# A four-layer graph network on one core: edges counted with two destinations per column, smaller first loads, score spreads by transposes, norms in pieces

## What was changed

- Counting: the one-hot has 128 columns, for the destination modulo 128, with weight 1 or 4096 (half of that for steps of -1 and 1), so that one product per chunk serves both destination tiles. Half the chunks go to each half of the PSUM bank. VectorE unpacks both counts afterwards, with rounding by addition of a large constant.
- Loads: x comes in three column pieces, the first issued by ScalarE's queue; the first weight blocks are issued between them. The first product waits for each part separately. x is transposed between its blocks, and four chunks instead of nine stand ahead of it.
- Spreads of scores go through a transpose instead of a product with the identity; the first spread comes two blocks later.
- Norms: VectorE adds epsilon (before: GpSimd); the scaled rows are written, and in the last layer transposed and copied, in two pieces each; the output is stored in three pieces.

The new constants, layout and loops, cut:

```diff
     KU = KD // 2
     UNIT = KU * D
     SLOTS, RAWS = 4, 3
-    ONEHOTS = 6
...
-    stepped = [c for c in range(LEAD) if c % 3 < 2]
-    for k, steps_here in enumerate((2, 3, 3, 3, 3)):
-        stepped.extend(behind[k][:steps_here])
+    ONEHOTS = 8
+    EARLY, PER_BLOCK = 4, 6
...
+    stepped = [c for c in range(EARLY) if c % 2 == 0]
+    for k in range(KD):
+        stepped.extend(behind[k][:4])
...
+    PACK, ROUND = 4096, 1.5 * 2 ** 23
+    GROUP = EC // 2
+    assert GROUP * P * PACK < 2 ** 24 and GROUP * P < PACK - 1
...
         misc_ps = ctx.enter_context(nc.psum_tensor("misc_ps", [P, BANK], F32))
-        CLEARED, WARM_SCORES, WARM_TURN, WARM_NORM = 4, 2, 3, 6
...
-            for k in range(KD):
+            def load_block(k):
                 sp.dma_start(w_raw[:, k // KU, k % KU * D:(k % KU + 1) * D], l0_w1[k * P:(k + 1) * P, 0:D])\
                     .then_inc(block_landed[k], 16)
+            def load_x(p):
+                cols = slice(2 * p * P, 2 * (p + 1) * P)
+                sp.dma_start(x_nat[:, :, cols], x.rearrange("(t p) n -> p t n", p=P)[:, :, cols])\
+                    .then_inc(x_landed[p], 16)
+            load_block(0)
+            sp.dma_start(edge_i[:, 0, :], dst.rearrange("(p c) -> p c", p=P)).then_inc(edges_landed, 16)
+            load_block(1)
+            load_x(1)
+            load_block(2)
+            load_block(3)
+            load_x(2)
+            load_block(4)
+            load_block(5)
...
-                sp.wait_ge(x_ready, T * 3 + t + 1)
-                sp.dma_start(out[t * P:(t + 1) * P, :], x_nat[:, t, :]).then_inc(stored, 16)
-            sp.wait_ge(stored, 16 * T)
+            for n, (t, q, size) in enumerate(outputs):
+                sp.wait_ge(x_ready, T * 3 + n + 1)
+                sp.dma_start(out[t * P:(t + 1) * P, q:q + size], x_nat[:, t, q:q + size]).then_inc(stored, 16)
+            sp.wait_ge(stored, 16 * len(outputs))
         @block.scalar
         def _(act):
+            cols = slice(0, 2 * P)
+            act.dma_start(x_nat[:, :, cols], x.rearrange("(t p) n -> p t n", p=P)[:, :, cols]).then_inc(x_landed[0], 16)
...
                     if c >= ONEHOTS:
                         act.wait_ge(onehot_used, c - ONEHOTS + 1)
-                    act.activation(onehot[:, c % ONEHOTS, 1, :], iota_b[:, :], ACT.Sign,
+                    act.activation(step[:, c % ONEHOTS, :], iota_b[:, :], ACT.Sign,
                                    bias=step_bias[:, c:c + 1]).then_inc(step_ready, 1)
...
-            act.wait_ge(edges_ready, 2)
-            steps(c for c in stepped if c < LEAD)
+            act.wait_ge(edges_ready, 1)
+            steps(c for c in stepped if c < EARLY)
+            high_block(0)
             xt_high(0, 0, heads_ps)
-            high_block(0)
+            high_block(1)
             steps(c for c in stepped if c in behind[0])
-            high_block(1)
+            high_block(2)
             xt_high(0, 1, heads_ps)
-            high_block(2)
             steps(c for c in stepped if c in behind[1])
             high_block(3)
             xt_high(0, 2, heads_ps)
...
             def rstd_of(l):
                 for t in range(T):
-                    pool.wait_ge(var_ready, T * l + t + 1)
-                    pool.tensor_scalar(var_eps[:, t:t + 1], mean_var[:, t, 1:2], LN_EPS, None, ALU.add)\
-                        .then_inc(eps_added, 1)
...
+                dve.wait_ge(var_ready, T * l + t + 1)
+                dve.tensor_scalar(var_eps[:, t:t + 1], mean_var[:, t, 1:2], LN_EPS, None, ALU.add).then_inc(eps_added, 1)
             def normalise(l, t):
                 dve.wait_ge(rstd_ready, T * l + t + 1)
...
-            def onehots(c):
+            def read_edges():
+                dve.wait_ge(edges_landed, 32)
+                dve.tensor_scalar(step_bias[:, :], edge_i[:, 1, :], -1.0, 0.5, ALU.mult, ALU.add).then_inc(edges_ready, 1)
+                dve.tensor_scalar(edge_high[:, :], edge_i[:, 0, :], float(P), None, ALU.is_ge).then_inc(edges_ready, 1)
+                dve.tensor_copy(edge_f[:, :], edge_i[:, 1, :])
+                dve.wait_ge(edges_ready, 2)
+                dve.scalar_tensor_tensor(edge_low[:, :], edge_high[:, :], float(-P), edge_i[:, 0, :], ALU.mult, ALU.add)
+                dve.tensor_scalar(weight_half[:, :], edge_high[:, :], (PACK - 1) / 2, 0.5, ALU.mult, ALU.add)
+                dve.tensor_scalar(weight_one[:, :], edge_high[:, :], PACK - 1.0, 1.0, ALU.mult, ALU.add)\
+                    .then_inc(edges_ready, 1)
+                dve.wait_ge(edges_ready, 3)
+            def make_onehot(c):
                 if c >= ONEHOTS:
                     dve.wait_ge(onehot_used, c - ONEHOTS + 1)
-                if c in stepped:
-                    dve.tensor_scalar(onehot[:, c % ONEHOTS, 0, :], iota_b[:, :], edge_f[:, 0, c:c + 1], 0.5,
-                                      ALU.is_equal, ALU.mult).then_inc(onehot_ready, 1)
-                else:
-                    dve.tensor_scalar(onehot[:, c % ONEHOTS, 0, :], iota_b[:, :], edge_f[:, 0, c:c + 1], None,
-                                      ALU.is_equal)
-                    dve.tensor_scalar(onehot[:, c % ONEHOTS, 1, :], iota_b[:, :], edge_f[:, 1, c:c + 1], 0.5,
-                                      ALU.is_ge, ALU.subtract).then_inc(onehot_ready, 1)
+                weight = weight_half if c in stepped else weight_one
+                ins = dve.tensor_scalar(onehot[:, c % ONEHOTS, :], iota_b[:, 0:P], edge_low[:, c:c + 1],
...
-                dve.tensor_tensor(count[:, :, 1:N], upto[:, :, 1:N], reach[:, :, 0:N - 1], ALU.subtract)
-                dve.tensor_tensor(count[:, :, 0:1], upto[:, :, 0:1], reach[:, :, N - 1:N], ALU.add)\
+                dve.scalar_tensor_tensor(packed[:, :, 1:N], upto[:, :, 1:N], center, reach[:, :, 0:N - 1],
+                                         ALU.add, ALU.subtract)
+                dve.scalar_tensor_tensor(packed[:, :, 0:1], upto[:, :, 0:1], center, reach[:, :, N - 1:N],
+                                         ALU.add, ALU.add).then_inc(packed_taken, 1)
+                dve.wait_ge(packed_taken, 1)
+                dve.tensor_scalar(high[:, :, :], packed[:, :, :], 1.0 / PACK, ROUND, ALU.mult, ALU.add)\
+                    .then_inc(packed_taken, 1)
...
+                dve.wait_ge(packed_taken, 2)
+                dve.scalar_tensor_tensor(count[:, 1, :], high[:, 0, :], -2 * ROUND, high[:, 1, :], ALU.add, ALU.add)\
+                    .then_inc(packed_taken, 1)
+                dve.wait_ge(packed_taken, 3)
+                dve.scalar_tensor_tensor(count[:, 0, :], count[:, 1, :], float(-PACK), packed[:, 0, :], ALU.mult, ALU.add)\
+                    .then_inc(packed_taken, 1)
+                dve.wait_ge(packed_taken, 4)
+                dve.scalar_tensor_tensor(count[:, 0, :], count[:, 0, :], -2 * center, packed[:, 1, :], ALU.add, ALU.add)\
                     .then_inc(count_ready, 1)
                 dve.wait_ge(count_ready, 1)
...
                 def scaled_norm(t):
                     dve.wait_ge(rstd_ready, T * l + t + 1)
-                    dve.tensor_scalar(x_nat[:, t, :], whole(t), mean_var[:, t, 0:1], rstd[:, t:t + 1],
-                                      ALU.subtract, ALU.mult).then_inc(x_ready, 1)
+                    split = BANK if l else 2 * P
+                    for cols, signal in ((slice(0, split), x_begun), (slice(split, D), x_ready)):
+                        dve.tensor_scalar(x_nat[:, t, cols], whole(t)[:, cols], mean_var[:, t, 0:1], rstd[:, t:t + 1],
+                                          ALU.subtract, ALU.mult).then_inc(signal, 1)
                 for t in range(T):
                     for c in range(2):
...
             dve.wait_ge(iota_ready, 1)
             dve.tensor_copy(iota_b[:, :], iota_i[:, :])
-            dve.wait_ge(edges_landed, 32)
-            dve.tensor_copy(edge_f[:, :, :], edge_i[:, :, :]).then_inc(edges_ready, 1)
-            dve.wait_ge(edges_ready, 1)
-            dve.tensor_scalar(step_bias[:, :], edge_f[:, 1, :], -1.0, 0.5, ALU.mult, ALU.add).then_inc(edges_ready, 1)
-            for c in range(LEAD):
-                onehots(c)
+            read_edges()
+            for c in range(EARLY):
+                make_onehot(c)
+            low_block(0)
             xt_low(0, 0, heads_ps)
             for k in range(KD):
-                low_block(k)
-                if k in (1, 3):
-                    xt_low(0, (k + 1) // 2, heads_ps)
+                if k < KD - 1:
+                    low_block(k + 1)
+                if k < XP - 1:
+                    xt_low(0, k + 1, heads_ps)
                 for c in behind[k]:
-                    onehots(c)
+                    make_onehot(c)
             low_half(2)
             biases()
             low_half(3)
...
                 add3(1, t)
                 variance(3, t)
-            for t in range(T):
-                normalise(3, t)
+            for t, q, size in outputs:
+                dve.wait_ge(rstd_ready, T * 3 + t + 1)
```

(141 more changed lines are left out.)

## What the kernel has to compute

```python
def gat(x, W, a_s, a_d, b):                    # per head: h is 256 x width
    h = x @ W
    e = leaky_relu((h @ a_s)[src] + (h @ a_d)[dst], 0.2)
    e = exp(e - segment_max(e, dst)[dst])
    alpha = e / (segment_sum(e, dst)[dst] + 1e-16)
    return segment_sum(h[src] * alpha, dst) + b

x = layernorm(x + gat(elu(gat8(x, W1)), W2))   # layer 0: 8 heads of 768, then one of 768
x = layernorm(x + gcn(x, W))                   # layer 1: degree-normalised sum of x @ W
x = layernorm(x + gat(elu(gat4(x, W1)), W2))   # layer 2: 4 heads of 512, then one of 768
x = layernorm(x + relu(gat12(x, W) + x @ Wres))  # layer 3: 12 heads of 64
```

## The kernel as it stood

| what | before |
|---|---|
| measured time, median of 3 (lowest to highest) | 433.28 us (433.09 to 434.04) |
| profiled execution, its own time | 433.22 us |
| its span in the trace | 431.4 us |
| TensorE matmul busy | 413.5 us, 96% |
| VectorE busy | 334.6 us, 78% |
| ScalarE busy | 251.6 us, 58% |
| chain that ended last, by engine | PE 87%, DVE 7%, ACT 3%, issue 1%, POOL 1% |
| mean granted TensorE clock | 0.991 |
| HBM read | 65.94 MB |

### Its profile

One profiled execution on the slowest core, in us unless ns is written; L12 is line 12 of the kernel. 1 busy time (PEld: TensorE's weight loads), 2 busy tenths in 40 slices (PEclk: granted clock), 3 DMA queues, 4 the chain that ended last, 5 costly groups with the idle time before them and its releaser, 6 DMA issues.

```text
span 431.4 us, 6508 instructions
## 1 busy us (share of the span) xinstructions
PE 413.5 (96%) x2473; PEld 360.5 (84%) x2473; DVE 334.6 (78%) x716; ACT 251.6 (58%) x389; POOL 11.1 (3%) x29
## 2 busy tenths in 40 slices
PE   7999999999999999999999999999999999999990
PEld 5888888888989889889898986887888888868890
DVE  5889898797786797797887467687597995585886
ACT  6685875853845656646657444314767884236962
POOL 1000000000000000000000000102000000000001
PEclk9999999999999999999999999999999999999996
DMA  8967758547357277175383223245457540000001
GB/s 296 366 204 257 253 206 294 186 130 275 108 195 242 79 267 243 57 262 196 109 258 120 74 76 120 74 146 180 154 177 200 183 157 2 0 2 0 2 0 74
DMA packets 25279, 67.15 MB, mean 156 GB/s; under 512 B 2144, under 2 KB 2208, under 8 KB 25248
## 3 DMA queue, kind: packets, MB, share of 16 engines
q1 hardware_dynamic: 25104, 66.71, 46.2%
q10 hardware_dynamic: 144, 0.02, 0.0%
HBM read 65.94 MB, written 0.79 MB: 155 GB/s over the span
## 4 chain that ended last, share of the span: by engine, by line
PE 87%; DVE 7%; ACT 3%; issue 1%; POOL 1%; DMA 0%; POOLq 0%; DVEq 0%; ACTq 0%
PE heads_ps L1425 27%; PE acc_ps L1455 26%; PE heads_ps L1540 12%; PE acc_ps L1480 4%; PE acc_ps L1425 3%; PE heads_ps L1595 2%; PE heads_ps L1824 2%; PE misc_ps L1569 2%; PE misc_ps L1487 2%; PE misc_ps L1510 1%; PE acc_ps L1712 1%; POOL rstd L833 1%; PE acc_ps L1487 1%; PE heads_ps L1802 1%; DVE w_lo L859 1%
## 5 line engine op out<-in xcount | busy, mean ns | idle before, releaser
L859 DVE TENSOR_TENSOR w_lo<-w_raw,w_hi 128x2304 fp32r<-128x2304 f32 (+1 forms) x48 | 109.4, 2287 | 19.0 <-ACT w_hi L539 19.0
L539 ACT ACTIVATE w_hi<-w_raw 128x2304 fp32r<-128x2304 f32 (+1 forms) x48 | 91.3, 1909 | 17.9 <-PE heads_ps L1425 13.5
L1425 PE MATMUL heads_ps<-w_hi,xt_hi 128*128 128x512 f32 x216 | 63.5, 357 | 0.0
L1425 PE MATMUL heads_ps<-w_hi,xt_lo 128*128 128x512 f32 x216 | 62.1, 350 | 0.0
L1425 PE MATMUL heads_ps<-w_lo,xt_hi 128*128 128x512 f32 x216 | 61.6, 348 | 0.0
L1455 PE MATMUL acc_ps<-w_hi,z_hi 128*128 128x512 f32 x216 | 47.4, 341 | 0.0
L1455 PE MATMUL acc_ps<-w_lo,z_hi 128*128 128x512 f32 x216 | 46.5, 337 | 0.0
L981 DVE SCALAR_TENSOR_TENSOR z<-heads_ps,bias_one,z 128x256 f32<-128x256 f32 x64 | 27.7, 478 | 24.2 <-ACT z L600 24.2
L1455 PE MATMUL acc_ps<-w_hi,z_lo 128*128 128x512 f32 x216 | 46.4, 337 | 0.0
L1455 PEld LDWEIGHTS acc_ps<-w_lo,z_hi 128*128 128x128 f32 x216 | 36.8, 188 | 4.8
L1455 PEld LDWEIGHTS acc_ps<-w_hi,z_lo 128*128 128x128 f32 x216 | 36.8, 188 | 4.8
(11 more groups left out here) (211 smaller groups left out, 675.3 us busy)
## 6 DMA issues: line engine op xcount, KB each, us to landing
w_raw<-in_L_gnn_W SPq DMA_DIRECT2D x32, 1152.0 KB, 5.6
w_raw<-in_L_gnn_W SPq DMA_DIRECT2D x16, 768.0 KB, 4.4
homes<-in_L_gnn_a_src SPq DMA_DIRECT2D x9, 384.0 KB, 5.0
homes<-in_L_gnn_a_dst SPq DMA_DIRECT2D x9, 384.0 KB, 6.4
w_raw<-in_L_gnn_W SPq DMA_DIRECT2D x6, 384.0 KB, 6.1
xb<-in_L_gnn_b SPq DMA_DIRECT2D x6, 384.0 KB, 5.4
homes<-in_L_gnn_att_src SPq DMA_DIRECT2D x4, 256.0 KB, 4.3
homes<-in_L_gnn_att_dst SPq DMA_DIRECT2D x4, 256.0 KB, 5.5
```

The source lines that it names most:

```text
L539: act.activation(w_hi[:, u % SLOTS, 0:size], w_raw[:, u % RAWS, 0:size], ACT.Copy).then_inc(split_hi, 1)
L859: dve.tensor_tensor(w_lo[:, j, 0:size], w_raw[:, u % RAWS, 0:size], w_hi[:, j, 0:size].bitcast(F32), ALU.subtract).then_inc(split_lo, 1)
L1425: ins = pe.matmul(to[:, q:q + size], x_part[:, k, tile_k], w_part[:, o + q:o + q + size], start=opens and not (shared and t == 1 and n == ...
```

## Measured

The kernel now needs 1.2% more time.

The kernel became slower: 438.48 us median (437.01 to 439.47), against 433.18 us (432.80 to 434.04) for the kernel before (the three runs above and a fourth); ratio 1.0117, 95% interval 1.0083 to 1.0150. The profiled execution took 438.13 us, with a span of 436.2 us (before 431.4 us).

A forecast was written before the change was run, and what follows sets the result against it. The prediction took TensorE, holding 87% of the chain that ended last, as the bound. Its terms, 3.7 - 0.4 + 3.0 + 1.2 + 0.8 + 0.3 = 8.6 us saved, gave 424.7 us, range 422.3 to 428.3.

The forecast's parts named there:

- The start of the second product: Layer 0: first product starting sooner and cheaper counts, less later x transposes, bring the second product 3.7 us earlier than 29.34 us.
- first product at 8.34 us, forecast 7: Kernel start: first product begins on high parts alone at about 7 us instead of 9.43 us, 2.4 us earlier.
- The unpacking: VectorE's unpacking of counts, about 2 us longer, is covered by the later first spread, leaving perhaps 0.4 us wait.
- The spreads of scores as transposes: Two-column spreads done as two transposes take 0.22 instead of 0.44 us; fourteen on the chain save 3.0 us.
- Layer 3's spreads: Four spreads of 0.89 us on layer 3's chain are halved; 1.2 us of 1.8 us counted, VectorE and ScalarE sharing the limit.
- The norms: Adding epsilon on VectorE instead of GpSimd saves 0.8 us at two or three chain places; scaling in pieces saves 0.3 us.
- the scaling in pieces: In the norms, scaling both tiles takes 1.09 us; done in pieces, TensorE starts perhaps 0.3 us sooner.
- the strongest way to no gain: TensorE waits 2 us more at the first attention, saved spread time becomes waits for VectorE; time 434.5 us.

## Review

### Why the prediction was wrong

The forecast was 424.7 us (422.3 to 428.3), faster by 8.6 us; measured were 438.48 us, slower by 5.3 us. The terms of the forecast add up; what failed above all is the first of them, an earlier start of the second product.

**The main cause is a ring of waits in the first two blocks of the first product.** A block is the twelve products of one weight block; a one-hot is the row that VectorE makes for each edge, with which TensorE counts the edges; the low part of x is what VectorE takes from a piece of x once TensorE has transposed it and ScalarE has copied the high part. The change put the transposes of the second and third x piece behind whole blocks of the product on TensorE, and left VectorE taking the low part of that piece ahead of the one-hots for the very counts that stand behind the transposes. So VectorE stood for 7.5 us at the low part, and TensorE then waited for one-hots; the blocks came every 7.9 and 7.4 us instead of every 3.2 us. With nothing changed but VectorE making the one-hots first, the kernel took 430.79 us: the ring, with the lower clock that came with it, costs 7.7 us and turns a gain of 0.6% into a loss of 1.2%. With the transposes put back ahead of the product instead, which opens the ring from TensorE's side, it took 433.98 us.

Point by point:

- *The start of the second product, forecast 3.7 us earlier: this step failed.* It came 7.2 us later (36.33 against 29.18 us). The forecast added up TensorE's own instructions between the blocks and took for granted that VectorE would have the one-hots ready. The sizes in that sum were right where nothing waited: six count instructions took 0.67 us, four transposes 0.45 us. What was not followed was VectorE's program order, though it stands in the diff: the low part of the next piece, then the one-hots.
- *The clock was not in the sum.* Under the ring, the second and third block took 3.44 and 3.20 us for twelve products that take 2.1 us at full pace, and were granted 0.56 and 0.61 after stretches in which TensorE was busy for half of the time. By these lengths the lower clock is some 2.4 us of the ring's 7.7 us, an estimate. With VectorE's order mended the clock read 1.00 there and the two blocks took 2.2 us each, so it was a consequence of the wait. Products of zeros in the waits left the second block at 3.47 us and brought only the third to 2.17 us (437.65 us, 0.8 us less, with overlapping intervals). The Trainium skill ("TensorE: Matmul & The Clock Gate", section "HAM oscillation — how this bites in real kernels") tells of a kernel in which long waits between bursts of products made each next burst start at the lower clock. This trace agrees in kind, with 0.56 and 0.61, but its single waits were shorter than those, at most 1.6 us.
- *The first block was slow.* Its twelve products took 4.12 us against 2.38 us before, also with the order mended (3.18 us with the transposes back ahead of it). The kernel before had a slow start too, but its counts took it: its first ten count instructions, ahead of the product, took 2.29 us, where ten took 1.11 us later (start us, length us, what):

```profile
3.87 2.29 PE misc_ps L1569 x10
```

A single one took 410 ns there and 274 ns later. The change moved counts and transposes from there to behind the blocks, so that the slow start fell on the product. That the new order is the reason is argued, not shown by a run; 16 products of zeros instead of 8 at the start left the block at 4.12 us. These 1.7 us are one reason why even the mended kernel reaches its second product at 29.61 us, 0.4 us behind the kernel before, and not 3.7 us ahead; others are the later edges and x (first product at 8.34 us, forecast 7) and, with about 1 us, counts that VectorE still paces in the second and third gap. The granted clock reads 1.00 in that block; the Trainium skill (same page, "Seeing it yourself") warns that such clock records have been seen to be unreliable, and this record disagrees with the durations beside it.
- *The unpacking, forecast to leave a wait of 0.4 us: mis-sized.* Its extra work was near the estimate of about 2 us: 1.85 us. But the later spread did not cover it: between the second and the third product another 2.2 us were lost (from 7.2 to 9.4 us behind), in waits of TensorE for scores and for the sums of the first head. With VectorE's order mended that stretch lost 2.2 us as well, and 1.3 us with the unpacking left out too: some 0.9 us are the unpacking's (the kernel's time fell by 0.8 us, with overlapping intervals), and not its whole 1.85 us, for then VectorE waits 0.89 us for the first spread in its later place. The other 1.3 us are a wait of TensorE for the sums of the first head; its cause was not isolated.
- *The spreads of scores as transposes, forecast 3.0 us on fourteen pairs: nearly right.* A pair took 0.22 instead of 0.44 us, but the first two fell into waits of TensorE (0.60 and 0.34 us). From the third product of layer 0 to the end of layer 2's products the changed kernel won back 3.3 us (9.4 to 6.1 us behind); eleven spreads at 0.22 us are 2.4 us of it.
- *Layer 3's spreads, forecast 1.2 us: right.* Three of them lay on the chain before, not four as the forecast counted. From its first products (391.63 before, 397.46 us after) to its late ones (417.75 and 422.42 us) the lag fell from 5.8 to 4.7 us. The chain between them now runs mostly on ScalarE (18 of the 24 us from 397 to 421 us) and only one spread is left on it, so the limit passed to ScalarE, as the forecast allowed for.
- *The norms, forecast 1.1 us: nearly nothing; the price was read from an odd row.* The forecast took 0.54 us for GpSimd's addition of epsilon from the last norm; in the other seven places it took 0.22 us, and VectorE's takes 0.15 us. In the last norm GpSimd's power, now its first instruction there, took 0.91 instead of 0.57 us (start us, length us; two rows before, one after):

```profile
426.78 0.54 POOL L830 TENSOR_SCALAR var_eps<-mean_var 128x1 f32<-128x1 f32 x1 [0.98 <-DVE mean_var L1012]
...
427.40 0.57 POOL L833 TENSOR_TENSOR rstd<-var_eps,minus_half 128x1 f32<-128x1 f32 x1
```

```profile
431.88 0.91 POOL L867 TENSOR_TENSOR rstd<-var_eps,minus_half 128x1 f32<-128x1 f32 x1 [1.56 <-DVE var_eps L1049]
```

From the start of the last statistics to the scaling it is 2.11 us before and 2.02 us after (425.89 to 428.00, 430.81 to 432.83). In layer 2's norm it is 3.03 us before and 3.04 us after from the last statistics to the transposes, so the scaling in pieces, forecast to let TensorE start 0.3 us sooner, gained nothing there.

What the forecast named as the strongest way to no gain, TensorE waiting 2 us more for VectorE at the first attention, did occur with 2.2 us, but as the smaller loss; the larger one was not on the list.

### What to carry to other kernels

When work is moved between the blocks of a product, write down for every wait what stands ahead of it in the program order of both engines: a low part taken ahead of one-hots looks like a saving of nothing, and cost 7.7 us here because it waited for a transpose behind the whole block. Busy times can't show this: TensorE's busy time even fell, from 413.5 to 411.6 us, and the lag between the same instruction in two traces, taken at three or four places, showed at once where the time went. A later place of a consumer hides a longer producer only as long as what comes behind the consumer has slack too: here the spread in its later place became a wait of 0.89 us itself once the unpacking was out of its way. And before a price is taken from one row, look at the other rows of the same instruction: 0.54 us was one of eight, and the other seven were 0.22 us.

### What the runs showed of the hardware that was not expected

The granted clock in the record read 1.00 from 7.8 to 11.8 us, while 12 products took 4.12 us against 2.38 us in the kernel before, where it read 1.00 as well. Products of zeros (16 at the start instead of 8) did not change this: 4.12 us again. And in the last norm GpSimd's first instruction for the second tile, which starts while VectorE scales the first tile, was longer than elsewhere by about the same in both kernels, whichever it was: the addition with 0.54 instead of 0.22 us before, the power with 0.91 instead of 0.54 us after. So moving the addition to VectorE saved only 0.1 us there. Why that place is slow stays open.
